# Layer 3 with paired feed-forward units, a clamped argument for the kink, and a new order of the mask sets

## What was changed

- The four feed-forward units become two pairs, (2, 3) and (4, 5): both units of a pair sum into the same C bank, and a pair has one output tile and one projection (`project`), in place of one for each unit. The constant is added when C is read, by ScalarE for unit 0 and the first pair, by VectorE for unit 1 and the second pair; the seeding of C (`seed_constant`) and the clearing matmuls ahead of it are gone.
- The table's threshold at 0 is gone, and a threshold at -2 takes its place. The kink at 0 is made from min(max(x, -2), 0), which VectorE writes in fp16 (`keep_negative`) and four matmuls with a scaled identity add to C (`negative`), for each of the six units.
- Arguments of the four feed-forward units come from 32x32 matmuls (`f_arguments`) in place of 128x128 ones; the repeating matmuls of unit 3, and the engines' copies of them, are replaced by DMAs on the queues of SyncE, GpSimd and ScalarE.
- The order of VectorE, ScalarE and TensorE in layer 3 is new: mask sets of a unit are made ahead of the product of the unit before it.
- Two weight packs of layer 1 are loaded as one; the pack of layer 3 is smaller.

```diff
-NTHR = len(BREAKS) - 1
+NIL = BREAKS.index(0.0)
+THRS = [b for b in BREAKS if b != 0.0]
+NTHR = len(THRS)
 THR_SETS = NTHR // 4
 DVE_SETS = THR_SETS - 1
 GROUPS_F = 4
 D_CHUNKS = [(0, XROWS - CROWS // 2), (XROWS - CROWS // 2, CROWS // 2)]
 FIRST_F = len(D_CHUNKS)
+FPAIRS = GROUPS_F // 2
 UNITS = FIRST_F + GROUPS_F
 F_ORDER = [0, 2, 1, 3]
-DMA_REP = FIRST_F + 2
+DMA_REP = FIRST_F + 1
 REP_BANKS = [2, 3, 4, 5]
-ARG_BANKS = [6, 6, 6, 2, 0, 3]
+ARG_BANKS = [6, 6, 2, 6, 3, 1]
 X4_BANKS, F2_BANKS = [2, 6], [4, 2]
 A_BANK, B_BANKS, C_BANKS = 0, [5, 4, 6, 5, 6, 5], [7, 1]
-XH_ORDER = [0, 1, 4, 5, 3]
+XH_ORDER = [0, 1, 3, 4, 5]
...
             for u in range(DMA_REP, UNITS):
                 pool.wait_ge(S["xh_ready"], arguments_ready(u))
-                for j in (2, 3):
+                for j in (2,) if u == DMA_REP else (2, 3):
...
+            def f_arguments(*units):
+                for p in range(4):
+                    q = slice(32 * p, 32 * p + 32)
+                    for u in units:
+                        g, to = F_ORDER[u - FIRST_F], 32 * ((p + pair_of(u)) % 4)
+                        mm = nc.tensor.matmul(psum[to:to + 32, ARG_BANKS[u], 0:CW], W["f0"][q, 32 * g:32 * g + 32],
+                                              x4[q, :], start=True, stop=True, skip_group_check=True)
+                return mm
...
             def close_c(u):
                 pe.wait_ge(S["t3_ready"], u + 1)
-                add16(t3, C_BANKS[u % 2], u).then_inc(S["c_mm"], 1)
+                add16(t3, c_bank(u), u).then_inc(S["c_mm"], 1)
             def constants(u):
-                pe.wait_ge(S["seeded"], u + 1)
+                if u == FIRST_F:
+                    pe.wait_ge(S["f_act"], 1)
+                elif u >= FIRST_F and opens(u):
+                    pe.wait_ge(S["f_dve"], 1)
                 for s in SET_ORDER:
-                    table(u, 2, C_BANKS[u % 2], s)
-            def project(u):
-                n = u - FIRST_F
-                g = F_ORDER[n]
+                    table(u, 2, c_bank(u), s)
+            def negative(u):
+                pe.wait_ge(S["neg_ready"], u + 1)
+                add16(xneg, c_bank(u), u, scaled=1)
...
             slopes(1, SET_ORDER[:2])
+            negative(0)
             close_c(0)
             slopes(1, SET_ORDER[2:])
             constants(1)
...
-            pe.wait_ge(S["f_ready"], 1)
+            pe.wait_ge(S["f_act"], 1)
             conv_part(0, 0)
             close_b(1)
             conv_part(0, 1)
+            negative(1)
             conv_part(0, 2)
             close_c(1)
             conv_part(0, 3).then_inc(S["d2_mm"], 1)
...
-            for u in (FIRST_F + 2, FIRST_F):
-                arguments(u, f_weights(u), x4, whole, whole).then_inc(S["h_mm"], 1)
-            pe.wait_ge(S["rep_act"], 2 * FIRST_F + 2)
-            pe.wait_ge(S["rep_dve"], 2 * FIRST_F + 2)
-            for j in range(4):
-                repeated(W["f0r"][:, 128:256], x4, whole, j, whole).then_inc(S["rep_mm"], 1)
-            pe.wait_ge(S["xh_ready"], arguments_ready(FIRST_F + 2))
-            for s in SET_ORDER:
-                if s < DVE_SETS:
-                    pe.wait_ge(S["mask_set"], DVE_SETS * FIRST_F + s + 1)
-                else:
-                    pe.wait_ge(S["sign_set"], FIRST_F + 1)
-                mm = table(FIRST_F, 0, A_BANK, s)
-            mm.then_inc(S["a_mm"], 1)
-            pe.wait_ge(S["xh_dve"], 1)
-            for s in SET_ORDER:
-                table(FIRST_F, 1, B_BANKS[FIRST_F], s)
+            f_arguments(FIRST_F + 3, FIRST_F + 1).then_inc(S["h_mm"], 1)
+            pe.wait_ge(S["rep_act"], 2 * FIRST_F + 1)
+            pe.wait_ge(S["rep_dve"], 2 * FIRST_F + 1)
+            f_arguments(FIRST_F + 2, FIRST_F).then_inc(S["h_mm"], 1)
+            pe.wait_ge(S["xh_ready"], arguments_ready(FIRST_F + 1))
+            slopes(FIRST_F, range(THR_SETS))
             constants(FIRST_F)
             close_b(FIRST_F)
-            pe.wait_ge(S["rep_dve"], 2 * FIRST_F + 3)
-            arguments(FIRST_F + 3, f_weights(FIRST_F + 3), x4, whole, whole).then_inc(S["h_mm"], 1)
-            pe.wait_ge(S["rep_act"], 2 * FIRST_F + 3)
-            arguments(FIRST_F + 1, f_weights(FIRST_F + 1), x4, whole, whole).then_inc(S["h_mm"], 1)
-            pe.wait_ge(S["rep_dve"], 2 * FIRST_F + 4)
+            negative(FIRST_F)
+            close_c(FIRST_F)
             for u in range(FIRST_F + 1, UNITS):
-                slopes(u, SET_ORDER[:2])
-                close_c(u - 1)
-                slopes(u, SET_ORDER[2:])
+                for s in SET_ORDER:
+                    wait_for_set(u, s)
+                    mm = table(u, 0, A_BANK, s)
+                mm.then_inc(S["a_mm"], 1)
+                for s in SET_ORDER:
+                    table(u, 1, B_BANKS[u], s)
+                close_b(u)
+                if opens(u):
+                    pe.wait_ge(S["xh_ready"], arguments_ready(UNITS - 1))
                 constants(u)
-                close_b(u)
-                if u == FIRST_F + 1:
-                    pe.wait_ge(S["xh_ready"], arguments_ready(u))
-                    pe.wait_ge(S["rep_act"], 2 * u + 2)
-                project(u - 1)
-            close_c(UNITS - 1)
-            project(UNITS - 1)
+                negative(u)
+                if u > FIRST_F and opens(u):
+                    project(pair_of(u) - 1)
+                close_c(u)
+            project(FPAIRS - 1)
...
+            def keep_negative(u):
+                n = unit_width(u)
+                if u >= 2:
+                    dve.wait_ge(S["c_mm"], u - 1)
+                if u != FIRST_F:
+                    dve.wait_ge(S["xh_ready"], arguments_ready(u))
+                nc.vector.tensor_scalar(xneg[:, u % 2, 0:n], xh[:, u, 0:n], BREAKS[0], 0.0, ALU.max, ALU.min
+                                        ).then_inc(S["neg_ready"], 1)
             copy_in(0, "d0b4")
             make_masks(0, [0, 1, 2])
...
             make_masks(1, [0, 1])
             times_b(0)
             make_masks(1, [2])
-            finish(0)
+            keep_negative(0)
+            keep_negative(1)
             times_a(1)
             times_b(1)
-            finish(1)
+            r0, nr = D_CHUNKS[1]
+            dve.wait_ge(S["c_mm"], 2)
+            nc.vector.tensor_scalar(inner(PA, r0, nr), rows(psum[:, C_BANKS[1], 0:nr * HALF]), vcol("c0"), None, ALU.add
+                                    ).then_inc(S["f_dve"], 1)
             for k, (r0, nr) in enumerate(OUT_CHUNKS):
                 c = cols(r0, nr)
                 dve.wait_ge(S["d2_mm"], k + 1)
                 nc.vector.scalar_tensor_tensor(x4[:, c], psum[:, X4_BANKS[k], 0:nr * HALF], V2[:, 7:8], x5[:, c],
                                                ALU.add, ALU.add).then_inc(S["x4_ready"], 1)
             copy_in(FIRST_F, "f0b4")
-            make_masks(FIRST_F, [0])
+            make_masks(FIRST_F, [0, 1, 2])
             dve.wait_ge(S["h_mm"], FIRST_F + 2)
             nc.vector.tensor_scalar(xh[:, FIRST_F, :], psum[:, ARG_BANKS[FIRST_F], 0:CW], vcol(f"f0b{F_ORDER[0]}"), None,
                                     ALU.add).then_inc(S["xh_dve"], 1)
-            make_masks(FIRST_F, [1, 2])
             dve.wait_ge(S["xh_dve"], 1)
-            copy_in(FIRST_F + 1, "f2b4")
             times_a(FIRST_F)
-            for u in range(FIRST_F + 1, UNITS):
-                make_masks(u, [0, 1])
-                times_b(u - 1)
-                make_masks(u, [2])
-                finish(u - 1)
+            keep_negative(FIRST_F)
+            times_b(FIRST_F)
+            make_masks(FIRST_F + 1, [0, 1, 2])
+            for u in range(FIRST_F + 1, UNITS - 1):
                 times_a(u)
+                make_masks(u + 1, [0, 1] if u == FIRST_F + 1 else [1])
+                keep_negative(u)
+                times_b(u)
+                make_masks(u + 1, [2])
+                if u + 2 < UNITS:
+                    make_masks(u + 2, [0])
+            keep_negative(UNITS - 1)
+            times_a(UNITS - 1)
             times_b(UNITS - 1)
-            finish(UNITS - 1)
+            dve.wait_ge(S["c_mm"], UNITS)
+            for r0, nr in OUT_CHUNKS:
+                c = cols(r0, nr)
+                nc.vector.tensor_scalar(fout[:, FPAIRS - 1, c], psum[:, C_BANKS[1], c], vcol("c0x2"), None, ALU.add
+                                        ).then_inc(S["f_dve"], 1)
...
-            def seed_constant(u):
-                n = unit_width(u)
-                if u >= 2:
-                    act.wait_ge(S["f_ready"], u - 1)
-                nc.scalar.copy(psum[:, C_BANKS[u % 2], 0:n], vcol("c0").to_broadcast([128, n])).then_inc(S["seeded"], 1)
...
-            act.wait_ge(S["c_clear"], 1)
-            seed_constant(0)
-            seed_constant(1)
             copies_out(0, "d0b4")
             signs(0)
             argument_out(0, cols(*D_CHUNKS[0]), 2)
             copies_out(1, "d0b4")
             signs(1)
             argument_out(1, cols(*D_CHUNKS[1]), 2)
-            seed_constant(2)
```

(70 more changed lines are left out.)

109 lines of the change are left out of this document (49 added, 60 removed).

## What the kernel has to compute

```python
def wsilu(x):
    xh = x.astype(jnp.float16)
    idx = jnp.clip(jnp.searchsorted(_BK, xh, side='left') - 1, 0, _A.shape[0] - 1)
    quad = _A[idx] * xh * xh + _B[idx] * xh + _C[idx]
    y = jnp.where(xh < _BK[0], jnp.float16(0.0), jnp.where(xh >= _BK[-1], xh, quad))
    return y.astype(out_dtype)
...
    h = wsilu(conv1x1(x, dc0_w, dc0_b))          # 32 -> 32 channels
    h = conv1x1(depthwise3x3(h, dc2_w, dc2_b), dc3_w, dc3_b)
    out = h + x
    f = wsilu(conv1x1(out, ffn0_w, ffn0_b))      # 32 -> 128 channels
    f1, f2 = jnp.split(f, 2, axis=1)
    f = conv1x1(f1 + f2, ffn2_w, ffn2_b)         # 64 -> 32 channels
    out = ((f + out) + x) * quant_step
```

## Where the time went without the edit

| | us |
|---|---|
| time, median of 3 (lowest, highest) | 140.93 (140.44, 140.94) |
| the profiled execution: its time, and the span of its slowest core | 141.8, 139.5 |
| TensorE busy, share of the span | 125.2, 90% |
| VectorE busy | 87.3, 63% |
| ScalarE busy | 71.2, 51% |
| layer 3 (window 105 to 136): TensorE, VectorE, ScalarE busy | 28.7, 24.3, 16.4 of 31.0 |
| window 126.5 to 131 (units 4 and 5): TensorE, VectorE busy | 4.50, 4.46 of 4.50 |

### Profiler output for the unedited kernel

The page is one execution under the profiler, slowest core; times in us unless marked ns, Lnnn a source line. Parts: engine busy times, 40 slices in busy tenths (PEclk is TensorE's granted clock), DMA queues, the critical chain, the costliest instruction groups (busy, mean ns, idle before and its releaser), DMA issues.

```text
span 139.5 us, 3721 instructions; the slowest of 8 cores (138.0 to 139.5 us)
## 1 busy us (share of the span) xinstructions
PE 125.2 (90%) x1574; PEld 72.7 (52%) x1574; DVE 87.3 (63%) x212; ACT 71.2 (51%) x148; POOL 32.6 (23%) x50
## 2 busy tenths in 40 slices
PE   6995898996979699999998989999898999899960
PEld 4743676665425344445445966563477564355420
DVE  6569913265910076595965463886895965979950
ACT  4767850066364669694863063641313934786300
POOL 8839500000000000000001896000592015330000
PEclk9999999999999999999999999999999999999996
DMA  4894300009119200000000000000000000404001
GB/s 121 200 273 142 110 5 5 0 5 185 45 35 255 72 0 0 0 0 5 0 0 0 5 0 5 0 5 0 0 0 0 7 5 0 113 16 107 5 0 58
DMA packets 3839, 6.21 MB, mean 45 GB/s; under 512 B 752, under 2 KB 2608, under 8 KB 3824
## 3 DMA queue, kind: packets, MB, share of 16 engines
q1 hardware_dynamic: 3600, 5.58, 15.1%
q0 software_dynamic: 192, 0.40, 1.1%
q10 hardware_dynamic: 32, 0.01, 0.0%
HBM read 4.98 MB, written 0.20 MB: 37 GB/s over the span
## 4 chain that ended last, share of the span: by engine, by line
PE 77%; DVE 12%; ACT 4%; issue 3%; DVEq 0%; ACTq 0%
PE psum L756 24%; PE psum L1001 8%; PE psum L578 5%; PE psum L566 4%; PE psum L886 3%; PE psum L957 3%; PE psum L835 2%; PE psum L694 2%; PE psum L572 2%; PE psum L1093 2%; PE psum L1046 2%; PE psum L868 2%; PE psum L986 2%; PE psum L1009 2%; PE psum L990 2%
## 5 line engine op out<-in xcount | busy, mean ns | idle before, releaser
L756 PE MATMUL psum<-keys_and_wv_then_pairs,w_w 128*64 128x392 f32 (+4 forms) x144 | 25.5, 506 | 1.3 <-DVE keys_and_wv_then_pairs L1291 1.1
L511 POOL TENSOR_SCALAR map_c<-keys_and_wv_then_pairs,vectors 32x392 f32<-32x392 f32 (+1 forms) x8 | 6.7, 837 | 61.2 <-DVE keys_and_wv_then_pairs L1328 60.6
L756 PEld LDWEIGHTS psum<-keys_and_wv_then_pairs,w_w 128*64 128x64 f32 x144 | 11.6, 135 | 14.5 <-issue 11.4
L578 PE MATMUL psum<-idle_zeros 128*128 128x256 bf16 x80 | 13.8, 299 | 1.0 <-DVE table_warmer L1158 1.0
L1001 PE MATMUL psum<-reached,act_tables 128*32 128x392 f16 (+2 forms) x288 | 12.7, 306 | 0.5 <-DVE reached L1463 0.4
L756 PE MATMUL psum<-keys_and_wv_then_pairs,w_dw 128*64 128x336 f32 (+2 forms) x48 | 8.6, 506 | 2.2 <-DVE keys_and_wv_then_pairs L1262 1.1
L1314 DVE TENSOR_SCALAR keys_and_wv_then_pairs<-psum,vectors 64x392 f32<-64x392 f32 (+5 forms) x15 | 8.2, 548 | 2.3 <-PE psum L756 2.2
L578 PEld LDWEIGHTS psum<-idle_zeros 128*128 128x128 bf16 x80 | 7.4, 107 | 4.2 <-issue 1.9
L1001 PEld LDWEIGHTS psum<-reached,act_tables 128*32 128x32 f16 x288 | 6.6, 96 | 5.7 <-DVE reached L1463 2.3
L1653 ACT ACTIVATE keys_and_wv_then_pairs<-psum,vectors 64x392 f32<-64x392 f32 (+5 forms) x15 | 7.8, 517 | 2.9 <-PE psum L756 2.7
L1667 ACT ACTIVATE keys_and_wv_then_pairs<-psum 64x392 f32<-64x392 f32 (+5 forms) x15 | 6.5, 435 | 4.4 <-PE psum L756 4.2
(11 more groups left out here) (214 smaller groups left out, 244.9 us busy)
## 6 DMA issues: line engine op xcount, KB each, us to landing
w_l<-pack_l SPq DMA_DIRECT2D x1, 768.0 KB, 5.4
w_dw<-pack_dw SPq DMA_DIRECT2D x2, 256.0 KB, 5.2
w_gate<-pack_gate SPq DMA_DIRECT2D x1, 464.0 KB, 7.0
x_parity<-xp SPq DMA_DIRECT2D x1, 392.0 KB, 5.0
near_products<-xq SPq DMA_DIRECT2D x1, 392.0 KB, 6.2
weighted<-argument SPq DMA_DIRECT2D x4, 98.0 KB, 2.9
weighted<-argument POOLq DMA_DIRECT2D x4, 98.0 KB, 3.1
w_w<-pack_w SPq DMA_DIRECT2D x2, 192.0 KB, 3.4
```

The source lines that it names most:

```text
L511: nc.gpsimd.tensor_scalar(inner(PC, r0, nr)[at:at + 32], src[:, first:first + nr, 1 + q:1 + q + SIDE - 1:2], V[lanes, VCOL["vb"]:VCOL["vb" ...
L578: nc.tensor.matmul(psum[:, bk, 0:IDLE], zeros[:, 0:128], zeros[:, :], start=True, stop=True)
L756: mm = nc.tensor.matmul(psum[MAIN[h], bk, 0:n * SIDE], w[:, x, h, :], maps[h][:, span(h, first, n, entries), x:x + SIDE], start=(x == 0 an ...
```

## Measured

The edit cost 0.71% of the run time.

| | before | after |
|---|---|---|
| time, median (lowest to highest, 6 runs each), us | 140.87 (140.44 to 140.98) | 141.80 (141.65 to 142.44) |
| ratio of the times, 95% interval | | 1.0071 (1.0041 to 1.0100) |
| span of the profiled execution's slowest core, us | 139.5 | 139.8 |
| TensorE, VectorE, ScalarE busy, us | 125.2, 87.3, 71.2 | 123.4, 86.0, 68.9 |

The kernel became 0.7% slower, although every one of the three engines has less to do. The time is that of the slowest core, and the cores differ by up to a microsecond in when they reach layer 3 and in how late their output lands, so the stretch between two instructions of the same core tells more than the spans.

The account below looks back on a forecast made before the run. TensorE was taken to bound the feed-forward units, VectorE close behind. A 0.6 us loss ahead of the convolution less 0.85 us kept behind it gave -0.25 us, so 140.6 us likeliest, range 139.6 to 141.6.

Parts of the forecast that it names:

- loss ahead of the convolution: Before the convolution: TensorE must add unit 0's clamp, made behind a mask, so it starts 0.5 us later; second clamp's add makes 0.6.
- gain behind the convolution: Feed-forward units after the convolution: earlier first products, some given back later, 0.85 us kept at the end.
- first product of unit 2: Feed-forward unit 2: starts about 0.65 us earlier relative to its input, no longer queued behind copies and masks.
- first product of unit 3: Feed-forward unit 3: starts about 1.15 us earlier relative to its input.
- The way to end slower that the prediction named: Unit 3's copies land a microsecond or more late, the later gain vanishes, 0.6 us ahead remain: some 141.5 us.
- 0.3 us back: From unit 3 to the end: part of the 1.15 us earlier start is given back, leaving 0.85 us.
- forecast wait of TensorE between units 3 and 4: Before unit 4's tables: TensorE waits some 0.8 us for unit 3's second product, behind two unit 4 masks on VectorE.
- landing of unit 3's copies: Unit 3's copies by DMA: take about 3 us and should land just before VectorE gets to that unit's masks.
- the price that was estimated for four adds: TensorE, each unit: four added adds cost 0.17 us, estimated from 0.67 us for 16 table matmuls.
- The clamp was estimated: VectorE, each unit: a short added fp16 clamp takes 0.15 to 0.2 us.

## Afterwards

### Why the prediction was wrong

Forecast were 140.6 us, 139.6 to 141.6 us and most likely no change; measured were 141.80 us, outside the range and 0.7% slower. The forecast was the sum of a loss ahead of the convolution and a larger gain behind it. The loss was read rightly, with a size a little too small; the gain did not come, and that is the step that failed. (The sum itself, 0.25 us off the 140.93 us then known, gives 140.7 and not 140.6 us; this changes nothing.)

**The main cause.** From the first product of the layer's input to the first output operation a core takes 30.57 us instead of 29.24. Of these 1.33 us, 0.76 us are lost ahead of the feed-forward units, where the new fp16 clamp of the argument is made too late for TensorE, and 0.58 us behind it, where copies made by DMA stand in ScalarE's and VectorE's way and eat a gain of 0.35 us. Nearly all of both is shown by runs: making unit 0's clamp before the next unit's masks took 0.42 us off, leaving the clamp out 0.63 of the 0.76 us, and taking unit 2's copies for all later masks, without an issue on ScalarE, 0.93 us off the part behind the convolution's output (19.79 to 18.86 us). The kernel's time grew by less than 1.33 us, from 140.87 to 141.80 us, since about 0.42 us was won outside the cores' spans (an estimate): the time exceeded the slowest span by 2.20 to 2.36 us before and by 1.82 to 1.88 us after. The forecast had no such gain, and without it the time would have been further outside the range.

**The loss ahead of the convolution: forecast 0.6 us, measured 0.76 us.** The mechanism was as described. TensorE waits for the clamp of unit 0, which VectorE makes only behind a mask set, and the convolution starts 0.61 us later, 7.21 us after the layer's input instead of 6.60. Two small terms were missing: the last steps of units 0 and 1 take 0.06 us longer each in their new form (0.39 to 0.45 and 0.36 to 0.42 us), which is about the 0.13 us that stay when the clamp is left out; no run took them back by themselves.

**The gain behind the convolution: forecast 0.85 us, measured a loss of 0.58 us.** This difference of 1.43 us outweighs all else. It splits as follows.

- The first product of unit 2 was forecast 0.65 us earlier in relation to the convolution's output and came 0.06 us earlier (a miss of 0.59 us). The forecast had no term for ScalarE's issue of a copy. It takes 0.66 us on ScalarE's own queue, ahead of the sign set of unit 2, and that sign set is what the product then waits for. With the copy given back to GpSimd the product came 0.59 us earlier on all 8 cores, which is the forecast gain. The Trainium skill says, in "DMA: Bandwidth & Descriptors", section "Issuing engines are not separate DMA queues", that issuing from several engines saves only the time on the sequencer that initiates, and that this is usually small relative to the transfer. Here the issue took 0.66 us against 2.8 to 2.9 us from issue to landing, the smaller of the two as the sentence has it, but what counted was that the 0.66 us lay on the path.
- The first product of unit 3 was forecast 1.15 us earlier, 0.5 us more than that of unit 2, and came 0.37 us earlier, 0.31 us more (a miss of another 0.19 us). The 0.19 us are not the copies': with the masks made from unit 2's copies the time between the two products is the same 3.73 us. The copies of unit 3 landed in time for VectorE, as forecast, but barely: ScalarE waited 0.45 to 0.56 us for them. With two queues in place of three VectorE of one core waited 1.68 us, TensorE's granted clock then fell to half for 3.4 us on three of the eight cores, and the kernel took 142.71 us. The way to end slower that the prediction named, late copies of unit 3, is what that run shows; in the changed kernel itself VectorE did not wait for them.
- From unit 3 to the end the forecast gave 0.3 us back (1.15 to 0.85, a figure set and not added up), and 0.95 us were given back (0.37 earlier to 0.58 later, a miss of 0.65 us). The forecast wait of TensorE between units 3 and 4 is there, only shorter than the 0.8 us forecast: on core 1, where unit 4's copies landed in time, its weight loads are idle for 0.62 us before the clamp and 0.37 us before the product of unit 3, its matmuls for 0.23 us before the clamp.

```profile
128.18 0.10 PEld L1029 LDWEIGHTS psum<-negative_argument,ident_f 128*32 128x32 f16 x4 [0.62 <-DVE negative_argument L1509]
128.18 0.35 PE L1029 MATMUL psum<-negative_argument,ident_f 128*32 128x392 f16 x4 [0.23 <-DVE negative_argument L1509]
...
128.66 0.10 PEld L1029 LDWEIGHTS psum<-b_times_x,ident_f 128*32 128x32 f16 x4 [0.37 <-DVE b_times_x L1500]
```

What was not forecast are 0.34 us for the copies of unit 4. Before, ScalarE read that unit's arguments ahead of unit 2's sign set, at 117.5 us (core 3 of the kernel before, the row below); now it reads them behind it, at 121.2 us on core 3, and VectorE waits for the copies until 126.5 us.

```profile
117.48 0.59 ACT L1727 ACTIVATE argument<-psum,vectors 128x392 f16<-128x392 f32 x1
```

The forecast looked at the landing of unit 3's copies and not at unit 4's. With the masks of units 4 and 5 made from unit 3's copies the stretch from the first product of unit 3 to that of unit 4 took 3.48 us in the median instead of 3.84, against 3.18 us in the kernel before; these 0.30 us belong to the loop of the engines, and they are as much as the forecast had given back in all.
- From unit 4 to unit 5 the time rose from 3.18 to 3.42 us, on a stretch that TensorE bounds with three blocks of tables, one projection and three blocks of adds where there had been two. Without the clamp and its adds it took 3.25 us, 0.17 us less, the price that was estimated for four adds; but the sum of the forecast has no term of its own for this stretch. Tables of the next unit put into it made it 0.33 us longer. Of the two projections that were removed, one had stood between units 3 and 4, where the loop of VectorE and TensorE and the copies now set the time; the other had run while VectorE made unit 5's second product, and the time from unit 5 to the output is 3.21 us now and was 3.15 us.

The clamp was estimated at 0.15 to 0.2 us, from no row, and its rows show 0.20 to 0.26 us. VectorE starts the next operation 0.17 us after one of 392 columns, so its length was not a cause.

### What to carry to other kernels

A small operation that is added to an accumulation costs what the engine before it has in its queue, not its own length: put its producer ahead of the long work as soon as its input is there. Before a DMA is issued from a compute engine, look at what stands behind the issue on that engine, and follow every transfer whose source is now written later, not only the one that was changed. On several cores the time is that of the worst one, so a copy that lands just in time on most of them is already too late. A wait for it can cost a second time: with two queues TensorE's granted clock was half for 3.4 us after the wait on three cores.

### What the runs showed of the hardware that was not expected

- The issue of one copy of 98 KB from ScalarE's queue took 0.66 us, and it kept ScalarE's next operation from starting. The same copies took GpSimd 0.55 to 0.88 us each, and SyncE's queue 0.54 to 1.37 us each, 4.3 us for its six (core 1).
- The stages of this program are steady to 0.03 us from core to core where only engines wait for engines, and spread by 0.44 us (unit 3 to unit 4), and up to 1.8 us with two queues, where they wait for a landing. A part of the spread goes by the core's number. In the kernel before, the last of unit 4's four copies lands 4.31 to 4.38 us after the issue of the first on the even cores and 3.92 to 3.96 us after it on the odd ones. In the kernels with three queues, ScalarE's copy of unit 3 took 2.77 to 2.91 us, but 4.37 to 4.48 us on two or three even cores in three of the profiled executions (clamp of unit 0 earlier, no clamp, masks from unit 3's copies). Why is left open.
- TensorE's granted clock fell in the middle of the layer where landings came late: on core 0 of the kernel with two queues to half, the lower of its two levels, from 125.98 us for 3.4 us, after TensorE had stood 1.96 us. It fell on cores 4 and 6 too, where VectorE had waited 0.55 and 0.63 us for the copies; core 2, with a wait of 0.52 us, and the odd cores kept the full clock. The changed kernel's own profiled execution has the full clock on all cores from 60 to 138 us.
- TensorE made the arguments of four feed-forward units with 16 matmuls of 32x32 tiles in 1.79 us with a wait for free banks in it, where two units took 1.58 us with 128x128 tiles, both in fp32 with 392 columns. The Trainium skill says, in "TensorEngine Tiling (Array Packing)", section "Key Properties", that different tiles can run weight loads and matmuls in parallel; the trace agrees: the 16 matmuls are 32 records of 0.50 us each (core 1), 16 us in sum, while the four records of the 128x128 tiles, 0.52 us each, are 2.1 us in sum for their 1.58 us.
